# Gated linear attention: another scheme of seven half products, and chunk sums that are seeded in PSUM

### What does this kernel compute?

```python
def reference(...):
    ...
    x = L0_attn_a_x
    x = x + _L0_attn_a_ref(_layernorm(x, axis=-1), ...)
    ...

def _L0_attn_a_ref(x, w_qkv, w_z, w_b, w_a, conv_w, dt_bias, A_log, norm_w, w_out):
    ...
    mixed = x @ w_qkv
    z = x @ w_z
    ...
    mixed = jax.nn.silu(jnp.sum(windows * conv_w[None, None], axis=2))
    q, k, v = jnp.split(mixed, [KEY_DIM, 2 * KEY_DIM], axis=-1)
    ...
    def step(state, inp):
        q_t, k_t, v_t, g_t, b_t = inp
        state = state * jnp.exp(g_t)[:, :, None, None]
        kv_mem = jnp.einsum('bhd,bhde->bhe', k_t, state)
        delta = (v_t - kv_mem) * b_t[:, :, None]
        state = state + jnp.einsum('bhd,bhe->bhde', k_t, delta)
        out_t = jnp.einsum('bhd,bhde->bhe', q_t, state)
        return (state, out_t)
    _, outs = jax.lax.scan(step, state0, (mv(q), mv(k), mv(v), mv(g), mv(beta)))
    ...
    core = norm_w * (core * rms_inv) * jax.nn.silu(z_heads)
    return core.reshape(Bx, Tx, VALUE_DIM) @ w_out
```

### What was edited?

The seven half products follow another scheme: the first product is copied by ScalarE into the second bank and starts the sums of three more there, two partial sums are kept in SBUF by ScalarE, and VectorE adds only two of the four results; products now fall into the slots at other places. In the scan, ScalarE writes the scaled product of Q and the old state, and the scaled old state, into the PSUM bank UB, and the products with u are added to them by TensorE. VectorE only copies the new state out, and ScalarE copies o. u has moved to the bank KB. On VectorE, the last tap of the convolution runs behind the state copy, and one section of the inverse has moved ahead of the convolution. GpSimd makes the weight sums in four operations of two tiles each, where one of three was larger.

```diff
-ORDER = (1, 2, 5, 4, 3, 7, 6)
+ORDER = (1, 2, 6, 5, 7, 3, 4)
 PRODUCTS = len(ORDER)
 UNIT_PRODUCTS = PAIRS * PRODUCTS
-ACT_STEPS, DVE_STEPS = (0, 3, 4), (1, 2, 5, 6)
+ACT_STEPS, DVE_STEPS = (0, 1, 2, 3, 6), (4, 5)
 PARTS = 7
-PLACE = {(0, 0): 2, (1, 1): 5, (0, 1): 3, (1, 0): 4}
-SUMS_AT = {1: 0, 2: 1, 5: 2, 7: 3, 6: 4}
-SUM_COUNT = {1: 1, 2: 1, 5: 2, 7: 3, 6: 4}
-Z_STAGE = {3: 0, 4: 1, 5: 2, 6: 0}
+PLACE = {(0, 0): 1, (1, 0): 2, (0, 1): 4, (1, 1): 3}
+POSITION = {1: 0, 2: 1, 4: 2, 3: 3, 5: 4, 6: 5, 7: 6}
+X_SUMS = {5: 1, 7: 2, 6: 3, 4: 4}
+SUMS_AT = {5: 0, 6: 1, 7: 2, 3: 3}
+RESULT = {1: (0, 0), 4: (1, 1), 5: (0, 1), 6: (1, 0)}
+Z_STAGE = {1: 0, 4: 1, 5: 2, 6: 0}
 
 
 def products_by(k):
 
-    return -(-UNIT_PRODUCTS * k // PER_UNIT)
+    return (UNIT_PRODUCTS * k + 2) // PER_UNIT
 
...
         def product_bank(g):
 
-            return (PROJ, ZB)[g % 2]
+            return (PROJ, ZB)[ORDER[pair_step(g)[1]] in (6, 7, 4)]
 
...
                 pair, step = pair_step(g)
                 unit, q = divmod(pair, PAIRS)
                 m, bank = ORDER[step], product_bank(g)
-                if g >= 2:
-                    if pair_step(g - 2)[1] in ACT_STEPS:
-                        e.wait_ge(on["act_read"], act_count(g - 2))
-                    else:
-                        e.wait_ge(on["dve_read"], dve_count(g - 2))
+                if step in (1, 2):
+                    e.wait_ge(on["act_read"], act_count(PRODUCTS * pair))
+                elif step in (3, 4, 5):
+                    e.wait_ge(on["act_read"], act_count(g - 2))
+                elif step == 6:
+                    e.wait_ge(on["dve_read"], dve_count(g - 2))
+                elif pair > 0:
+                    e.wait_ge(on["dve_read"], dve_count(g - 2))
                 if step == 0:
                     e.wait_ge(on[f"w_pair{pair % 2}"], 32 * (pair // 2 + 1))
-                if m in SUM_COUNT:
-                    e.wait_ge(on["w_sum"], 4 * pair + SUM_COUNT[m])
-                if pair == 0 and m not in (2, 5):
-                    e.wait_ge(on["part_sum"], {1: 1, 6: 2, 7: 3, 4: 4, 3: 5}[m])
+                if m in SUMS_AT:
+                    e.wait_ge(on["w_sum"], 4 * pair + SUMS_AT[m] + 1)
+                if pair == 0 and m in X_SUMS:
+                    e.wait_ge(on["part_sum"], X_SUMS[m])
                 if pair == PAIRS * HK:
                     e.wait_ge(on[f"x_load{2 + step % 2}"], 16 * (step // 2 + 2))
-                weight = {3: w_pair[:, pair % 2, 0, 0:2, :], 4: w_pair[:, pair % 2, 1, 2:4, :]}.get(m)
                 if m in SUMS_AT:
                     weight = w_sums[:, SUMS_AT[m], :, :]
+                else:
+                    i, k = {1: (0, 0), 2: (0, 1), 4: (1, 1)}[m]
+                    weight = w_pair[:, pair % 2, i, 2 * k:2 * k + 2, :]
                 for j in range(2):
-                    made = e.matmul(bank[:, :], weight[:, j, :], part(0, m)[:, j, :], start=j == 0 and step < 3, stop=j == 1,
+                    made = e.matmul(bank[:, :], weight[:, j, :], part(0, m)[:, j, :], start=j == 0 and m in (1, 5), stop=j == 1,
                                     skip_group_check=True)
                 made.then_inc(on["product"], 1)
...
-                    if at > 0:
-                        e.wait_ge(on["o_add"], at)
                     for r in range(REP):
                         rhs = resid[:, r, :] if t > 0 else v_tok[:, N % 2, 0, r, :]
-                        made = e.matmul(two(UB, 0)[:, r, :], invT[:, t, r, :], rhs, start=True, stop=True)
+                        made = e.matmul(two(KB, REP * P)[:, r, :], invT[:, t, r, :], rhs, start=True, stop=True)
                     made.then_inc(on["u_pe"], 1)
 
...
+                    if t > 0:
+                        e.wait_ge(on["seeded"], LINKS * N + t)
+                    elif at > 0:
+                        e.wait_ge(on["o_copy"], at)
                     if t < NC - 1:
                         for r in range(REP):
-                            made = e.matmul(two(KB, REP * P)[:, r, :], k_scaled[:, r, :], u[:, r, :],
-                                            start=True, stop=True)
-                        made.then_inc(on["s_pe"], 1)
+                            made = e.matmul(two(UB, 0)[:, r, :], k_scaled[:, r, :], u[:, r, :],
+                                            start=t == 0 and r == 0, stop=True, skip_group_check=True)
                     for r in range(REP):
                         made = e.matmul(two(UB, REP * P)[:, r, :], decay[:, s, r, t, :], u[:, r, :],
-                                        start=True, stop=True)
+                                        start=False, stop=True, skip_group_check=True)
                     made.then_inc(on["a_pe"], 1)
...
                 e.wait_ge(on["product"], g + 1)
+                bank = product_bank(g)[:, :]
                 if step == 0:
-                    if pair >= 2:
-                        e.wait_ge(on["dve_read"], len(DVE_STEPS) * (pair - 1))
-                    e.mul(common[:, pair % 2, :], product_bank(g)[:, :], -1.0).then_inc(on["act_read"], 1)
+                    if pair > 0:
+                        e.wait_ge(on["act_read"], act_count(g - 1))
+                    e.copy(ZB[:, :], bank).then_inc(on["act_read"], 1)
+                elif step in (2, 3):
+                    if pair > 0:
+                        e.wait_ge(on["dve_read"], len(DVE_STEPS) * pair)
+                    e.copy(partial[:, step - 2, :], bank).then_inc(on["act_read"], 1)
                 else:
                     wait_result_free(e, unit, q, step)
-                    e.copy(result_place(q, step), product_bank(g)[:, :]).then_inc(on["act_read"], 1)
+                    e.copy(result_place(q, step), bank).then_inc(on["act_read"], 1)
...
-                    if t > 0:
-                        e.wait_ge(on["o_add"], at)
-                        for r in range(REP):
-                            made = e.activation(q_state[:, r, :], two(QB, 0)[:, r, :], ACT.Copy,
-                                                scale=e_gc[:, N // HK, REP * (N % HK) + r, t:t + 1])
-                        made.then_inc(on["q_state"], 1)
...
                             made = e.activation(k_scaled[:, r, :], QB[:, 2 * P:3 * P], ACT.Copy,
                                                 scale=k_weight[:, N % 2, t, r:r + 1])
                         made.then_inc(on["k_scaled"], 1)
+                    if t > 0:
+                        e.wait_ge(on["o_copy"], at)
+                        for r in range(REP):
+                            made = e.activation(two(UB, REP * P)[:, r, :], two(QB, 0)[:, r, :], ACT.Copy,
+                                                scale=e_gc[:, N // HK, REP * (N % HK) + r, t:t + 1])
+                        if 0 < t < NC - 1:
+                            e.wait_ge(on["state"], LINKS * N + t)
+                            e.wait_ge(on["chunk_exp"], 2 * N + t // HALF + 1)
+                            for r in range(REP):
+                                made = e.activation(two(UB, 0)[:, r, :], state[:, r, :], ACT.Copy,
+                                                    scale=chunk_decay[:, N % 2, r, t:t + 1])
+                        made.then_inc(on["seeded"], 1)
 
...
-                    e.wait_ge(on["o_add"], at + 1)
+                    e.wait_ge(on["a_pe"], at + 1)
+                    if t < NC - 1:
+                        e.wait_ge(on["state"], LINKS * N + t + 1)
+                    if at >= O_RING:
+                        e.wait_ge(on["oT_pe"], at - O_RING + 1)
+                    e.copy(o[:, at % O_RING, :, :], two(UB, REP * P)).then_inc(on["o_copy"], 1)
+                    e.wait_ge(on["o_copy"], at + 1)
...
             def read_product(g):
                 pair, step = pair_step(g)
                 unit, q = divmod(pair, PAIRS)
-                total, bank = common[:, pair % 2, :], product_bank(g)[:, :]
                 e.wait_ge(on["product"], g + 1)
-                if step == 1:
-                    e.wait_ge(on["act_read"], act_count(g))
-                else:
-                    e.wait_ge(on["dve_read"], min(dve_count(g) - 1, len(DVE_STEPS) * pair + 2))
-                if step in (1, 2):
-                    e.tensor_tensor(total, bank, total, ALU.add).then_inc(on["dve_read"], 1)
-                else:
-                    wait_result_free(e, unit, q, step)
-                    e.tensor_tensor(result_place(q, step), bank, total, ALU.subtract).then_inc(on["dve_read"], 1)
+                e.wait_ge(on["act_read"], act_count(g))
+                wait_result_free(e, unit, q, step)
+                e.tensor_tensor(result_place(q, step), product_bank(g)[:, :], partial[:, 5 - step, :], ALU.add).then_inc(
+                    on["dve_read"], 1)
...
+            def convolve(slot, taps):
+                for i in range(4):
+                    n = unit_at_only(slot, 2 + 2 * i)
+                    if n is not None:
+                        p = 4 * n + i
```

(122 more changed lines are left out.)

7 lines of the change are left out of this document (3 added, 4 removed).

### What does the profiler show before the change?

One profiled execution on the slowest core, in us unless ns is written; L12 is line 12 of the kernel. 1 busy time (PEld: TensorE's weight loads), 2 busy tenths in 40 slices (PEclk: granted clock), 3 DMA queues, 4 the chain that ended last, 5 costly groups with the idle time before them and its releaser, 6 DMA issues. The chain is left out here.

```text
span 4290.5 us, 82720 instructions
## 1 busy us (share of the span) xinstructions
PE 4038.1 (94%) x29435; PEld 2303.8 (54%) x29435; DVE 3436.5 (80%) x8528; ACT 2504.0 (58%) x5895; POOL 1008.7 (24%) x1110
## 2 busy tenths in 40 slices
PE   6899999999999999999999999998799999999999
PEld 4455555555555555555555555555444444444444
DVE  4788888888888888888888888887455989998940
ACT  2466666666666666666666666666545656564633
POOL 2223333333333333433333433322200000000000
PEclk9999999999999999999999999999999999999999
DMA  3223343333343433343333333333502545454520
GB/s 127 81 70 76 76 97 75 82 80 77 77 97 71 116 78 83 77 91 76 83 77 84 77 87 79 82 76 87 117 1 83 163 150 168 153 174 151 183 64 10
DMA packets 290730, 402.97 MB, mean 94 GB/s; under 512 B 25774, under 2 KB 125362, under 8 KB 290258
## 3 DMA queue, kind: packets, MB, share of 16 engines
q1 hardware_dynamic: 253458, 330.57, 25.1%
q0 software_dynamic: 36864, 67.13, 11.5%
HBM read 288.56 MB, written 113.25 MB: 94 GB/s over the span
## 5 line engine op out<-in xcount | busy, mean ns | idle before, releaser
L669 PE MATMUL bank<-x_blocks,rows_b 128*128 128x512 f32 x1920 | 915.3, 606 | 8.9 <-DVE raw L1270 5.7
L1369 DVE SCALAR_TENSOR_TENSOR conv<-raw,conv_w,conv 128x1024 f32<-128x1024 f32 x384 | 516.5, 1345 | 18.5 <-ACT conv L995 9.4
L669 PEld LDWEIGHTS bank<-x_blocks,rows_b 128*128 128x128 f32 x1920 | 355.3, 197 | 320.0 <-issue 286.3
L823 PE MATMUL bank<-w_out_unit,oT 128*128 128x512 f32 x1008 | 489.3, 608 | 0.9 <-ACT out_stage L918 0.9
L1114 ACT ACTIVATE k_scaled<-o 128x128 f32<-128x128 f32 x512 | 154.0, 302 | 409.5 <-DVE o L1405 298.1
L669 PE MATMUL bank<-x_blocks,w_pair 128*128 128x512 f32 x768 | 366.8, 607 | 16.7 <-DVE common L1267 16.7
L1649 PE MATMUL bank<-xnT_f,w_gu 128*128 128x512 f32 x704 | 323.1, 602 | 1.2 <-ACT xnT_f L2148 0.9
L1668 PE MATMUL bank<-w_down,hidden 128*128 128x512 f32 x704 | 316.8, 593 | 1.7 <-DVE x_blocks L1727 1.7
L1658 PE MATMUL bank<-xnT_f,w_gu 128*128 128x512 f32 x704 | 316.8, 593 | 0.5 <-DVE hidden L1689 0.5
L2218 ACT ACTIVATE step_decay<-dt,rate 128x512 f32<-128x512 f32 x256 | 183.5, 720 | 219.5 <-DVE h L2327 217.3
L1456 POOL DMA_DIRECT2D x_after<-out_stage x256 | 222.0, 870 | 347.8 <-ACT out_stage L918 342.0
(11 more groups left out here) (266 smaller groups left out, 8613.8 us busy)
## 6 DMA issues: line engine op xcount, KB each, us to landing
x_after<-out_stage POOLq DMA_DIRECT2D x256, 256.0 KB, 4.6
rows_b<-bc_rows SPq DMA_DIRECT2D x256, 256.0 KB, 3.5
rows_c<-bc_rows SPq DMA_DIRECT2D x256, 256.0 KB, 3.7
w_pair<-in_w_qkv SPq DMA_DIRECT2D x128, 256.0 KB, 3.4
decay<-gc_rows SPq DMA_DIRECT2D x64, 512.0 KB, 4.7
z<-z_rows SPq DMA_DIRECT2D x64, 512.0 KB, 4.9
z_rows<-x_blocks SPq DMA_DIRECT2D x96, 256.0 KB, 3.8
w_pair<-in_w_z SPq DMA_DIRECT2D x64, 256.0 KB, 3.2
```

What stands on the lines that cost most here:

```text
L669: made = e.matmul(bank[:, :], weight[:, j, :], part(0, m)[:, j, :], start=j == 0 and step < 3, stop=j == 1, skip_group_check=True)
L823: made = e.matmul(out_rows(N, t)[:, :], turned_to(N, t)[:, r, :], w_out[:, N % 2, r, :], start=r == 0, stop=r == REP - 1)
L1369: e.scalar_tensor_tensor(acc, raw[:, i, tap:tap + T], conv_w[:, tap, col:col + 1], acc, ALU.mult, ALU.add).then_inc(on["conv"], 1)
```

### What were the times without the change?

| what | before |
|---|---|
| time, median of 3 runs | 4295.72 us (4293.87 to 4295.82) |
| profiled execution, its own time | 4292.53 us |
| span of the profiled execution | 4290.5 us |
| mean granted TensorE clock | 0.979 |
| TensorE busy | 4038.1 us (94%) |
| VectorE busy | 3436.5 us (80%) |
| ScalarE busy | 2504.0 us (58%) |
| GpSimd busy | 1008.7 us (24%) |

### Faster or slower?

New time over old: 0.9781, so faster.

| | before | after |
|---|---|---|
| time, median | 4295.77 us (4293.87 to 4296.44) | 4200.29 us (4198.01 to 4207.56) |
| ratio, 95% interval | 1 | 0.9781 (0.9764 to 0.9798) |
| span of the profiled execution | 4290.5 us | 4195.9 us |
| TensorE busy / idle (span less busy) | 4038.1 / 252.4 us | 3998.5 / 197.4 us |
| VectorE, ScalarE busy | 3436.5, 2504.0 us | 3081.7, 2789.1 us |

The change made the kernel faster by 95 us. The two spans differ by 94.6 us: 55.0 us of that were idle time of TensorE (252.4 less 197.4), and 39.6 us were busy time, for the same work of 29,435 and 29,437 matmul instructions.

The account below looks back on a forecast made before the run. The prediction took TensorE to bound the attention stage, with about 145 us idle over 32 units; VectorE's relief of 9 us a unit would bring back about half, 75 us, giving 4220 us, range 4165 to 4278.

Parts of the forecast that it names:

- TensorE bounds the stage: Attention stage: TensorE busy 474.6 of 500 us, waiting 75.8 us for the residual and 40.8 us for the first state.
- The change can only win back idle time, about 75 us of it.: TensorE in the attention stage: matmul count unchanged, so about half of some 145 us idle time, 75 us, comes back.
- 9 us a unit come off VectorE: VectorE, per unit of 91 us: reads, additions for o and state updates save 4.1 + 3.3 + 1.6 = 9 us.
- The scan's part: VectorE in the scan, per unit: 8 additions for o go (3.3 us), 6 pairs of state updates become copies (1.6 us).
- A pair of state updates: VectorE in the scan: each of 6 pairs a unit, 2 x 0.341 us, becomes a copy of about 0.41 us.
- The six reads: VectorE, per unit: 6 of 12 reads of half products, 0.684 us each, leave it, 4.1 us in all.
- The last tap behind the state copy: VectorE's convolution: its last tap runs behind the state copy, taking away most of the wait for the first state (40.8 us).
- Some new gaps appear for ScalarE: TensorE's waits: ScalarE gains 11 us a unit, going from 62% to about 74% busy, so some new gaps appear.
- If ScalarE's new work held TensorE by 0.5 us in each of 256 slots: Strongest way to the other side: 0.5 us a slot beyond VectorE's relief, ending near 4,350 us; chance of slower overall 0.11.

### Why was the prediction right in its number, and where its steps missed?

The main cause of the measured outcome is the new set of half products, and not the scan that was changed with it. With the projections changed alone, the kernel took 4199.21 us (ratio 0.9777), against 4200.29 us with all of the change; with the scan changed alone it took 4310.52 us, 0.31% more than before. The projections' gain has two parts that add up: the places of the products in the slots (alone: 4265.15 us, 0.72% less) and the scheme itself, with its reads and weight sums (alone, in the old places: 4229.98 us, 1.47% less).

- *TensorE bounds the stage, and its waits for the residual and for the first state (the one copied after a unit's first chunk) are what can be won.* Right: these waits were 116.6 us (75.8 and 40.8) between 400 and 3200 us, and 23.6 us are left after the change.
- *The change can only win back idle time, about 75 us of it.* This step failed. Idle time fell by 55.0 us, less than forecast; TensorE's busy time fell by 39.6 us for the same matmuls, which the sum had no term for. In the trace before, the granted clock fell to half (0.50 in one window of 2 us) behind waits of about 2 us; one less the clock comes to 44 us between 400 and 2800 us, and to none after. Fewer waits gave time twice: in that stretch the waits listed for TensorE fell from 106.5 to 59.8 us, 46.7 us, and the loss by the clock by 44. The split is not exact: with the new places alone the loss by the clock fell to 20 us, and busy time did not fall (4038.9 us).
- *9 us a unit come off VectorE, and that relief brings the gain.* VectorE's busy time fell by 354.8 us, 11.1 us a unit, but in other parts than forecast. The scan's part was put at 4.9 us a unit; changed alone it took 93.4 us off, 2.9 a unit. (A pair of state updates was put at 2 x 0.341 us, but the two overlap: 130 updates were busy for 38.9 us, 0.60 a pair.) The six reads were put at 4.1 us; taking them from VectorE saves 99.7 us, 3.1 a unit. The rest is mostly stalls, which the next point tells. And the conclusion did not hold: with the scan changed alone the kernel got slower. The residual's wait fell from 66.2 to 47.4 us, but TensorE waited for the state 52 times in place of 26 (43.4 us after 39.3), 13.6 us of waits for ScalarE came up, and why TensorE's busy time grew by 12.9 us is open. With the new projections alone, the six reads given back to VectorE cost 10 to 13 us (4211.78 us).
- *What the prediction did not see* is where the 21 half products of a unit fall. In the sixth slot VectorE finishes a section of the inverse before the residual. With one product of 1.9 us ahead of it, TensorE ran dry for 2.14 us; with two, for 0.71 us. It also did not see that GpSimd's weight sums held VectorE: one multiplication took 2.08 in place of 0.22 us, and the subtraction of 128x1024 took 2.35 in place of 1.22 us on average. With the sums made narrow in the kernel before, these stalls went, VectorE's busy time fell by 126 us and the time was 4263.36 us. The new places alone end the stall of the subtraction and move the other (an addition of 0.21 us takes 1.39); the new scheme in the old places still has two (0.86 and 0.81 us in place of 0.29 and 0.22); with both there is none. So the gains of about 33 us from the narrow sums and from the places overlap in part, and are not to be added.
- *The last tap behind the state copy takes the wait for the first state.* It did: with VectorE's order changed alone it fell to 2.7 us. But the residual's wait grew to 109.6 us, and the time fell by 0.2% only.
- *Some new gaps appear for ScalarE.* Right: three waits about once a unit, 40.0 us between 400 and 2800 us against 1.0 before.
- *If ScalarE's new work held TensorE by 0.5 us in each of 256 slots beyond VectorE's relief, the time would end near 4,350 us.* It did not come to that, though the direction shows in the scan changed alone (0.31% slower). The sum was also off: 128 us beyond the relief, on 4296 us, is about 4424 us; 4350 is 128 us above the forecast.

So 4220 us was near 4200 us partly by luck, through errors that cancel in part: 75 us from idle time where 55.0 came, and nothing from the busy time, which gave 39.6.

What stays open is why the scheme, with as many VectorE reads as before, still gives over 50 us beyond the places (4211.78 against 4265.15 us). The traces show VectorE without a pause ahead of the first state for 16.5 us before, 15.8 us with the places alone, and 14.8 us with the new scheme and the reads put back. Between 400 and 2800 us the places alone lose 20 us by the clock and the scheme with the reads put back none, and TensorE's listed waits are 90.3 against 68.2 us. Two causes fit. One is GpSimd's sums, which still hold VectorE with the places alone and no longer with the new scheme (busy time of VectorE 3401.0 against 3310.2 us, with as many reads); the old scheme in the new places with narrow sums would tell, and was not run. The other is which of a pair's products VectorE reads: in the old scheme the last two of a pair are its reads, in the other one of the last two. Both are argued, not tested.

### What carries over to other kernels?

Where a recurrence runs between blocks of independent matmuls, count for each slot how much independent work stands between a link and its answer, and spread the blocks by the slots in which the other engine is late; here that was one line and a third of the gain. Watch what follows the blocks to their new places, as GpSimd's sums did here. Work taken off a busy engine pays only where something waits for it, so look at the wait and at what stands ahead of it, not at the busy share. If moving one link makes another wait by as much, as VectorE's new order did here twice, the order of its work is not what is short.

### What did the runs show of the hardware?

- In the kernel before, waits of about 2.1 us were followed in most units by the clock at half, in a stretch where TensorE was otherwise fully busy (clock 1.00 at 882 us, 0.50 at 888 us). A single wait need not do it: one of 2.14 us that ended at 1533.6 us had no dip behind it. Nor does it take 2 us: with the new scheme in the old places, a wait of 1.54 us that ended at 679.4 us was followed by a clock of 0.50, and one of the same length a unit earlier, at 589.7 us, was not. With the projections changed alone the waits were at most 1.2 us, and no window of 10 us was below 0.99 in 2400 us.
- GpSimd's sums of 1.56 and 1.01 us held a VectorE multiplication of 0.22 us for 2.08 us, and whether and where they met depended on the places of the matmuls that release the sums: with the new places, an addition of 0.21 us was held for 2.62 us instead.
- Granted clock and modelled busy time do not run in step: the new places alone cut the dips from 44 to 20 us and left busy time at 4038.9 us.
